# A routed transformer stack on one core: the routing turned and gathered in another order

## What was changed

The scores are turned behind head 1. The loads of `w_k`, `b_v`, `w_v` are issued behind the transfers of head 1, those of `w_o` and `ln2` behind head 3. HS has 257 columns, the last of which holds the score, so that one product of 257 columns takes the place of a product of 256 and one of 1. E is kept in ET and lives on; the rotary rows are made at the start of `routed_ffn` on TensorE, ahead of the turning of h, and copied by ScalarE; E is turned in place, four tiles at a time, behind units 4 to 7 of the gated layer. In the gated layer GpSimd adds the one and multiplies by up, ScalarE copies up out of PSUM, and VectorE keeps the reciprocal and the product with the gate.

```diff
--- before.py
+++ after.py
...
-        E = sb("b0_E", [P, NT, P])
+        E = K.ET
...
-            load_routed(sp, K, w, ROUTED_LOADS[1:9])
+            load_routed(sp, K, w, ROUTED_LOADS[1:4])
...
+                if h == 1:
+                    load_routed(sp, K, w, ROUTED_LOADS[4:7])
+                if h == 3:
+                    load_routed(sp, K, w, ROUTED_LOADS[7:9])
...
-            dve.wait_ge(s_g, 3)
-            dve.tensor_copy(K.ROPE[:], rope_ps[:]).then_inc(s_gc, 1)
...
-            for q in range(4):
-                act.wait_ge(s_et, q + 1)
-                act.activation(ET[:, 4 * q:4 * q + 4, :], et_ps[:, 4 * q:4 * q + 4, :], ACT.Copy).then_inc(s_etc, 1)
...
-                if h == 3:
+                if h == 1:
...
-                    pe.matmul(g_ps[:, b, 0:D], E[:, b * TB + i, :], HS[:, b * TB + i, :], start=(i == 0), stop=(i == TB - 1),
-                              skip_group_check=True)
-                for i in range(TB):
-                    ins = pe.matmul(g_ps[:, b, D:D + 1], E[:, b * TB + i, :], K.SCORE[:, b * TB + i:b * TB + i + 1],
-                                    start=(i == 0), stop=(i == TB - 1), skip_group_check=True)
+                    ins = pe.matmul(g_ps[:, b, 0:D + 1], E[:, b * TB + i, :], HS[:, b * TB + i, :], start=(i == 0),
+                                    stop=(i == TB - 1))
                 ins.then_inc(s_g, 1)
-            pe.wait_ge(K.s_loaded["rope_tab"], 16)
-            for k in range(2):
-                for b in range(B):
-                    for i in range(TB):
-                        ins = pe.matmul(rope_ps[:, k, b * P:(b + 1) * P], K.rope_tab[:, i, k * P:(k + 1) * P],
-                                        E[:, b * TB + i, :], start=(i == 0), stop=(i == TB - 1))
-            ins.then_inc(s_g, 1)
-
-            for q in range(4):
-                for t in range(4 * q, 4 * q + 4):
-                    ins = pe.transpose(et_ps[:, t, :], E[:, t, :], K.ident[:])
-                ins.then_inc(s_et, 1)
...
+            def one_more(u):
+                pool.wait_ge(s_eg, u + 1)
+                pool.tensor_scalar(e2[:, u % 2, :], e1[:, u % 2, :], 1.0, None, ALU.add).then_inc(s_one, 1)
+
+            one_more(0)
+            one_more(1)
+            for u in range(FF1 // P):
+                pool.wait_ge(s_gate, u + 1)
+                pool.wait_ge(s_up, u + 1)
+                pool.tensor_tensor(mT[:, u, :], e2[:, u % 2, :], sq[:, u % 2, :], ALU.mult).then_inc(s_m, 1)
+                if u + 2 < FF1 // P:
+                    pool.wait_ge(s_m, u + 1)
+                    one_more(u + 2)
...
+            dve.wait_ge(s_rot, 1)
...
-                gate, up = big[:, u % 4, 0:S], big[:, u % 4, S:2 * S]
-                dve.wait_ge(s_eg, u + 1)
-                c.link(dve.tensor_scalar(e2[:, u % 2, :], e1[:, u % 2, :], 1.0, None, ALU.add))
+                gate = big[:, u % 4, 0:S]
+                dve.wait_ge(s_one, u + 1)
                 c.link(dve.reciprocal(e2[:, u % 2, :], e2[:, u % 2, :]))
-                c.link(dve.tensor_tensor(e2[:, u % 2, :], e2[:, u % 2, :], gate, ALU.mult))
-                dve.tensor_tensor(mT[:, u, :], e2[:, u % 2, :], up, ALU.mult).then_inc(s_m, 1)
+                dve.wait_ge(s_up, u + 1)
+                dve.tensor_tensor(e2[:, u % 2, :], e2[:, u % 2, :], gate, ALU.mult).then_inc(s_gate, 1)
...
+            act.wait_ge(s_tab, 1)
+            act.activation(ROPE[:].rearrange("p k s -> p (k s)"), o_ps[:], ACT.Copy).then_inc(s_rot, 1)
...
+                act.activation(sq[:, u % 2, :], big[:, u % 4, S:2 * S], ACT.Copy).then_inc(s_up, 1)
+                if u >= 4:
+                    q = u - 4
+                    act.wait_ge(s_et, q + 1)
+                    act.activation(K.ET[:, 4 * q:4 * q + 4, :].rearrange("p t s -> p (t s)"), o_ps[:], ACT.Copy).then_inc(s_etc, 1)
...
+            pe.wait_ge(K.s_loaded["rope_tab"], 16)
+            for k in range(2):
+                for b in range(B):
+                    for i in range(TB):
+                        ins = pe.matmul(o_ps[:, k * S + b * P:k * S + (b + 1) * P], K.rope_tab[:, i, k * P:(k + 1) * P],
+                                        K.ET[:, b * TB + i, :], start=(i == 0), stop=(i == TB - 1))
+            ins.then_inc(s_tab, 1)
...
+                if u >= 4:
+
+                    q = u - 4
+                    pe.wait_ge(s_etc, q)
+                    for t in range(4):
+                        ins = pe.transpose(o_ps[:, t * P:(t + 1) * P], K.ET[:, 4 * q + t, :], K.ident[:])
+                    ins.then_inc(s_et, 1)
...
-    K.HS, K.ET = sb("HS", [P, NT, D]), sb("ET", [P, NT, P])
-    K.SCORE, K.SEL, K.NSEL = sb("SCORE", [P, NT]), sb("SEL", [P, NT]), sb("NSEL", [P, NT])
+    K.HS, K.ET = sb("HS", [P, NT, D + 1]), sb("ET", [P, NT, P])
+    K.SCORE, K.SEL, K.NSEL = K.HS[:, :, D], sb("SEL", [P, NT]), sb("NSEL", [P, NT])
```

More of the change, by code:

```diff
@@ L915, in route @@
 def route(nc, K, w):
-    HS, ET, SEL = K.HS, K.ET, K.SEL
+    HS, SEL = K.HS, K.SEL
     with ExitStack() as ctx:
@@ L935, in route @@
         s_ps = ps("b0_s", [P, NT, P])
-        et_ps = s_ps
         r_ps = ps("b0_r", [P, 512])
@@ L939, in route @@
         rope_ps = ps("b0_rope", [P, 2, S])
-        (s_st, s_mv, s_rstd, s_hs, s_sc, s_spr, s_srow, s_hit, s_tot, s_sel, s_rank, s_rc, s_e, s_et, s_etc, s_g, s_gc, s_pool,
+        (s_st, s_mv, s_rstd, s_hs, s_sc, s_spr, s_srow, s_hit, s_tot, s_sel, s_rank, s_rc, s_e, s_g, s_gc, s_pool,
          s_cst) = (
-            sem("b0_" + n) for n in "st mv rstd hs sc spr srow hit tot sel rank rc e et etc g gc pool cst".split())
+            sem("b0_" + n) for n in "st mv rstd hs sc spr srow hit tot sel rank rc e g gc pool cst".split())
         brow, s_brow, s_bt = sb("b0_brow", [H1 + KV1, 2, HD1]), sem("b0_brow_s"), sem("b0_bt")
@@ L1034, in _ @@
             with dve.Fori(0, NT) as t:
-                dve.tensor_scalar(HS[:, ds(t, 1), :], K.X[:, ds(t, 1), :], mv[:, ds(t, 1), 0], rstd[:, ds(t, 1)],
+                dve.tensor_scalar(HS[:, ds(t, 1), 0:D], K.X[:, ds(t, 1), :], mv[:, ds(t, 1), 0], rstd[:, ds(t, 1)],
                                   ALU.subtract, ALU.mult).then_inc(s_hs, 1)
@@ L1042, in _ @@
                     dve.wait_ge(s_sc, t - 1)
-                dve.scalar_tensor_tensor(out=prod[:, t % 2, :], in0=HS[:, t, :], scalar=1.0, in1=K.w_router[:],
+                dve.scalar_tensor_tensor(out=prod[:, t % 2, :], in0=HS[:, t, 0:D], scalar=1.0, in1=K.w_router[:],
                                          op0=ALU.mult, op1=ALU.mult, accum_out=K.SCORE[:, t:t + 1]).then_inc(s_sc, 1)
             dve.wait_ge(s_sc, NT)
-            dve.tensor_copy(spread[:], K.SCORE[:].rearrange("p (t a) -> p t a", a=1).broadcast_to([P, NT, P])).then_inc(s_spr, 1)
+            dve.tensor_copy(spread[:], K.SCORE.rearrange("p (t a) -> p t a", a=1).broadcast_to([P, NT, P])).then_inc(s_spr, 1)
             dve.wait_ge(s_cst, 1)
@@ L1220, in routed_ffn @@
         (s_sq, s_rs, s_h, s_tr, s_hT, s_qk, s_t, s_rope, s_v, s_vc, s_s, s_mx, s_nb, s_ex, s_rd, s_pn, s_pt, s_ptc, s_o, s_oc,
-         s_y, s_x1, s_gu, s_eg, s_dv, s_m, s_pool, s_out) = (
-            sem("b1_" + n) for n in ("sq rs h tr hT qk t rope v vc s mx nb ex rd pn pt ptc o oc y x1 gu eg dv m pool out").split())
+         s_y, s_x1, s_gu, s_eg, s_dv, s_m, s_pool, s_out, s_tab, s_rot, s_et, s_etc, s_up, s_one, s_gate) = (
+            sem("b1_" + n) for n in ("sq rs h tr hT qk t rope v vc s mx nb ex rd pn pt ptc o oc y x1 gu eg dv m pool out tab rot et etc up one gate").split())
         ctx.callback(sem.clear)
@@ L1438, in values @@
                     pe.wait_ge(s_oc, g)
+                else:
+                    pe.wait_ge(s_rot, 1)
                 for e in range(2):
@@ L1519, in outputs @@
                     t = g * GT + k
-                    dve.scalar_tensor_tensor(out=out[:, g % 2, k, :], in0=K.HS[:, t, :], scalar=K.NSEL[:, t:t + 1],
+                    dve.scalar_tensor_tensor(out=out[:, g % 2, k, :], in0=K.HS[:, t, 0:D], scalar=K.NSEL[:, t:t + 1],
                                              in1=y_ps[:, g % 2, k, :], op0=ALU.mult, op1=ALU.add).then_inc(s_o, 1)
```

## What the kernel has to compute

```python
scores = einsum('btd,d->bt', hidden, w_router)
_, idx = top_k(scores, 128)                     # of 1024 rows in each batch
idx = sort(idx); x = hidden[b, idx]; sel_scores = scores[b, idx]     # 256 rows in all
h = rms_norm(x) * ln1
q, k, v = h @ wq + bq, h @ wk + bk, h @ wv + bv                       # 16 and 8 heads of 128
q, k = rotary(q, pos=idx), rotary(k, pos=idx)
x1 = x + causal_attention(q, k, v) @ wo
h2 = rms_norm(x1) * ln2
processed = x1 + (silu(h2 @ w_gate) * (h2 @ w_up)) @ w_down
gate = sigmoid(sel_scores)
output = hidden with rows idx set to gate * processed + (1 - gate) * x
```

## Where the time went without the edit

| | us |
|---|---|
| median of 3 runs (lowest, highest) | 1893.35 (1891.57, 1896.76) |
| the profiled execution: its own time, its span | 1897.89, 1895.8 |
| routing stage: first and last row (VectorE L1018, ScalarE L1111) | 771.32 to 877.40 |
| routed layer: first row, start of the first turning of h on TensorE (L1249) | 880.45, 883.26 |
| gated layer on VectorE, 8 units: first (L1327) to last (L1330) | 1011.75 to 1035.05 |
| one unit: add one (L1327), reciprocal (L1328), times gate (L1329), times up (L1330) | 0.29, 1.75, 0.42, 0.42 |
| GpSimd, a product of 128x256 with 128x256 (L1265, mean) | 0.728 |
| GpSimd, 128x256 times a scalar (L1271, mean) | 0.480 |
| granted clock 770 to 822.79, 822.79 to 860, 860 to 900 | 0.67, 0.77, 0.87 |

### Its profile

How to read it: one execution, slowest core, us unless ns; L and a number is a source line. 1 busy time by engine, 2 the same in 40 slices (tenths; PEclk the granted TensorE clock), 3 DMA queues, 4 the chain that set the end, 5 groups by cost and what they waited for, 6 DMA issues and landing times. The chain is left out here.

```text
span 1895.8 us, 30332 instructions
## 1 busy us (share of the span) xinstructions
PE 1575.7 (83%) x8692; PEld 1041.7 (55%) x8692; DVE 1311.7 (69%) x3488; ACT 1084.2 (57%) x2339; POOL 1084.6 (57%) x1256
## 2 busy tenths in 40 slices
PE   4669999999999855358987389999999999989798
PEld 2413333333333314236565378888888888878566
DVE  4467777777777603561435589999999999994342
ACT  1105666666666641120040269999999999997241
POOL 5301465564554663100220469999999999985253
PEclk9858999999999977678998699999999999999899
DMA  3311001001010001660101000000000010000000
GB/s 119 124 34 32 22 19 34 17 24 28 18 31 21 2 1 45 230 205 10 51 39 45 1 1 1 1 1 1 1 1 1 1 45 1 1 1 1 1 23 23
DMA packets 39284, 59.53 MB, mean 31 GB/s; under 512 B 8808, under 2 KB 33280, under 8 KB 38272
## 3 DMA queue, kind: packets, MB, share of 16 engines
q1 hardware_dynamic: 39168, 58.14, 9.4%
HBM read 40.94 MB, written 16.78 MB: 30 GB/s over the span
## 5 line engine op out<-in xcount | busy, mean ns | idle before, releaser
L1877 POOL TENSOR_SCALAR c_R<-c_Z,c_negtau 128x256 f32<-128x256 f32 x519 | 589.1, 1172 | 50.7 <-DVE c_negtau L1946 29.0
L588 ACT ACTIVATE a_PT<-a_sc 128x512 f32<-128x512 f32 x576 | 316.2, 601 | 260.7 <-PE a_sc L653 258.2
L493 DVE TENSOR_REDUCE a_mpart<-a_nat 128x1 f32<-128x512 f32 (+3 forms) x640 | 378.0, 632 | 124.7 <-PE a_nat L620 78.6
L1832 ACT ACTIVATE c_R<-c_Z,c_negtau 128x256 f32<-128x256 f32 x1017 | 425.9, 517 | 3.3 <-DVE c_negtau L1946 1.7
L1913 DVE BATCH_NORM_STATS2 c_stat<-c_R 128x6 f32<-128x512 f32 x576 | 380.7, 678 | 1.3 <-ACT c_R L1832 1.3
L617 PE MATMUL a_nat<-KS,QS 96*128 96x512 bf16 (+3 forms) x768 | 253.6, 348 | 68.5 <-DVE a_mpart L493 35.9
L460 POOL TENSOR_SCALAR_AFFINE_SELECT a_PT<-a_PT 128x512 f32<-128x512 f32 x128 | 79.2, 638 | 267.1 <-ACT a_PT L588 267.1
L1749 PE MATMUL c_z<-mem,c_R 128*128 128x256 f32 x1024 | 231.5, 379 | 0.0
L653 PE MATMUL a_sc<-QS,KS 128*128 128x512 bf16 (+3 forms) x768 | 218.4, 330 | 3.1 <-ACT a_PT L588 2.3
L1749 PEld LDWEIGHTS c_z<-mem,c_R 128*128 128x128 f32 x1024 | 192.9, 190 | 25.4
L617 PEld LDWEIGHTS a_nat<-KS,QS 96*128 96x128 bf16 x768 | 74.5, 98 | 202.4 <-DVE a_mpart L493 162.5
(11 more groups left out here) (329 smaller groups left out, 2302.2 us busy)
## 6 DMA issues: line engine op xcount, KB each, us to landing
qk_parts<-a_parts SPq DMA_DIRECT2D x4, 1536.0 KB, 5.9
QS<-qk_parts SPq DMA_DIRECT2D x192, 32.0 KB
KS<-qk_parts SPq DMA_DIRECT2D x192, 32.0 KB
made<-m_made SPq DMA_DIRECT2D x24, 256.0 KB, 2.8
mem<-made SPq DMA_DIRECT2D x3, 2048.0 KB, 7.8
X<-in_L_attn_x_dram SPq DMA_DIRECT2D x1, 2048.0 KB, 8.4
ternary<-a_W_T SPq DMA_DIRECT2D x1, 2048.0 KB, 6.3
mem<-in_L_ffn_wq_dram SPq DMA_DIRECT2D x1, 2048.0 KB, 14.4
```

What stands on the lines that cost most here:

```text
L493: dve.tensor_reduce(mpart[:, b, j:j + cnt, i, k0 // 512], src, AX.X, ALU.max).then_inc(s_max, 1)
L588: act.activation(PT[:, n % 3, c, :], sc[:, u % 3, :], ACT.Exp, scale=SCALE0).then_inc(s_exp, 1)
L1832: act.activation(split(i, h) if r < NR else whole(i, h), Z[:, slot(i), h, :], ACT.Relu, bias=threshold(i, r, h)).then_inc(s_ra[r], 1)
L1877: pool.tensor_scalar(split(i, h) if r < NR else whole(i, h), Z[:, slot(i), h, :], threshold(i, r, h), 0.0, ALU.add, ALU.max).then_inc(s_rp ...
```

## Measured

The kernel now needs 1.5% less time.

The changed kernel takes 1865.53 us (median of 4 runs, 1864.71 to 1866.51) against 1894.81 us for the kernel before on the same chip (4 runs, 1891.57 to 1896.76): a ratio of 0.9847 with an interval of 0.983 to 0.9864, 29 us less.

A forecast was written before the change was run, and what follows sets the result against it. The prediction took a chain over several engines to bound the kernel, each move worth what it takes off that chain. Terms of 13 + 4 + 4 + 4 = 25 us saved gave 1868 us, range 1858 to 1881.

The forecast's parts named there:

- The sum: Whole kernel: ranks 13, gather 4, rotary rows 4 and gated layer 4 us, 25 us saved, all on the chain.
- The step on routing: Routing: counting ends near 830.5 us, then heads set the time, ending near 836; ranks about 13 us earlier, small new stall.
- The gather: Gather behind the ranks: loses two score products of 1.84 us, 3.7 us together, entered as 4 us.
- The rotary rows: From the gather's end to the turning of h: 11.4 us instead of 15.7, 4 us saved.
- The gated layer: Eight gated units: about 2.3 us of VectorE each instead of 2.9, VectorE barely the limit; 4 us saved.
- The way to the other side: Heads 4 and 6 stall 10 us or more each, rotary rows 15, units 3.2; ends near 1900 us; slower 0.02.

## Review

### Why the prediction was right

The forecast was 1868 us, between 1858 and 1881, and faster; measured were 1865.53 us and a ratio of 0.9847. The sum said 25 us; the stages of the two traces, counted from the first row of routing, give 27.9. That the two are so close is in part luck: the four terms of the sum came to 23.6 us, 1.4 less than forecast, TensorE's clock brought 4.9 us that the sum didn't have, and 0.6 went elsewhere.

**The main cause, 12.2 of the 27.9 us, is that the ranks of the selected rows start earlier, because two waits were shortened together.** Before, VectorE waited 22.65 us for the scores, which TensorE turned only behind head 3 of the memory layer's products, and then counted for 26 us; the counting ended 77.6 us into routing, 7.7 us after the last head. Behind head 1 the turning lets the counting start 17.4 us earlier (34.0 us into routing in place of 51.5), and it ends 5.7 us ahead of the heads. From there on the heads set the time, and they end 4.0 us earlier: their buffers waited 8.08 us for a transfer behind the routed layer's weights, now 5.7 us in two parts, and TensorE's clock falls less (0.95 granted from the end of head 1 to that of head 7, 0.87 before). With the turning alone put back behind head 3 the kernel took 1871.2 us, the ranks 4.9 us later; with the loads alone put back ahead of the heads' transfers 1872.0 us, the ranks 5.2 us later. So either edit without the other still brings the ranks about 7 us forward, and both 12, not 14: moving the loads serves the counting too, since head 3, behind which the scores were turned, no longer stands behind the stall at head 2 (the counting starts 7.4 us earlier by the loads alone). The same two edits alone in the kernel before gave 1881.0 us against 1893.7 (ratio 0.9937, 0.9915 to 0.996), with the ranks 11.8 us earlier. So 12 of the 28 us are theirs.

**The step on routing held in its outcome.** It said that the counting would end near 830.5 us, the heads near 836 and the ranks come 13 us earlier, with a small new stall. In the clock of the profile before (which began routing 4.86 us later) these were 831.4, 837.1 and 12.2 us; the new stalls are 3.74 and 1.98 us at heads 4 and 6. What was sized wrongly is the stall: most of the 8.08 us was to come back. Beyond the 1.3 to 1.4 us that ScalarE waits ahead of a head in any case, the stalls cost about 6.7 us before and 3.2 now, so about half came back. Still the heads behind head 1 took 33.0 us in place of 38.3; the rest stands beside the higher clock, which the step didn't name. Heads 0 and 1 ended 1.2 us later in this execution, as in some others with the same code up to there.

**The gather: 4 us forecast, 4.4 measured.** Two products of scores at 1.84 us each are gone, forecast at 3.7 us. With only the turning and the loads changed, and these products still there, the stretch from the ranks to the last gathered row was already 17.3 us in place of 18.2: 0.9 us came with the earlier ranks (the first 16 products with rows took 5.47 us in place of 6.40, at 0.66 of the clock in place of 0.56), and the other 3.5 with the rest of the change.

**The rotary rows: 4 us forecast, 3.4 measured.** They stay on the chain in their new place, and at 9.0 us they are even longer there, behind 3.38 us of idleness of TensorE and at 0.81 of the clock, than the 7.4 us of before at 1.00 (7.3 us when put back); what the move saves is the turning of E and its copy at the end of routing. With both put back there, the stretch from the last gathered row to the turning of h was 15.5 us in place of 12.2.

**The gated layer: 4 us forecast, 3.5 measured; its limit was named wrongly.** A unit takes 2.25 us in place of 2.9, as forecast (2.3). But VectorE was to stay just the limit, and it isn't quite: the loop over two units through ScalarE, GpSimd and VectorE takes 4.5 us and VectorE waits 0.15 to 0.20 us in every second unit for GpSimd. The term that was mis-sized is GpSimd's adding of the one: 0.85 us, where 0.48 was taken from another GpSimd operation of the same shape. With all of it back on VectorE the eight units took 23.71 us, as before, and the kernel 1872.7 us.

**What the sum left out is TensorE's clock, 4.9 us.** Before, TensorE was idle for 6.65 us ahead of the turning of h, between routing and the routed layer, and from there to the first rotated unit it was granted 0.50 of the full clock, 1.2 GHz: 5.84 us. Now the rotary rows run just ahead, the stretch is granted 1.00, 2.4 GHz, and takes 3.62 us. With the rotary rows and the turning of E put back at the end of routing it was 5.85 us at 0.50 again. The Trainium skill says on its page "TensorE: Matmul & The Clock Gate", in part 1, that "the default state is throttled, and activity releases the throttle"; the trace agrees, with 0.50 behind the 6.65 us of idleness and 1.00 behind the rotary rows.

The products with w_down behind the last gated unit show the same. Before, TensorE worked for 1.9 of the 7.5 us ahead of the last 18 of them, and these took 6.88 us at 0.60 of the clock; now shorter units and the turning of E keep it at work, and they take 4.15 us at 1.00. This needs both parts of the change: from the last gated product to the sum behind w_down it is 4.3 us with both, 6.6 with the turning of E back in routing, 6.0 with the arithmetic back on VectorE, and 7.0 before. The rows of before for the turning of h and for these products, and the window from the first gated exponential to the sum behind w_down:

```profile
883.26 1.12 PE L1249 MATMUL b_y<-ident,b_h 128*128 128x128 f32 x4 [6.65 <-DVE b_h L1237]
...
1035.10 6.88 PE L1480 MATMUL b_y<-w_down,b_mT 128*128 128x256 f32 x18 [1.68 <-DVE b_mT L1330]
```

```profile
core 0: us, PE busy (x) PEld busy (x) DVE busy (x) ACT busy (x) POOL busy (x), PEclk, DMA share, GB/s
1011.34:1042.09 30.75, 24.35 (x88) 18.93 (x87) 22.88 (x35) 3.16 (x9) 0.00 (x0) 0.80 0.00 0
```

That window is granted 0.80 of the clock before and 0.99 in the changed kernel.

**The way to the other side did not come about**: a stall of 10 us and more at heads 4 and 6, rotary rows of 15 us and gated units of 3.2 us were named; 3.74 and 1.98, 9.0 and 2.25 us were measured. The 0.8 us that the writing back of rows is longer lie in idle time at its two changes of stage. Ahead of it TensorE is idle for 5.35 us in place of 4.86, as in all four experiments on the changed kernel (5.35 or 5.36); behind it VectorE is idle for 3.67 us in place of 3.37, and 3.38 again with the gated arithmetic back on VectorE, so that this part comes with GpSimd's and ScalarE's new steps. Why a change of stage gets longer stays open.

### What to carry to other kernels

Where two engines' strands meet (here counting and the heads), price both ends after the edit: the gain of one strand stops where the other becomes last. Here the counting started 17 us earlier and the ranks came 12 us earlier; either edit alone was worth about 7. Work that has to stand on the chain anyway is best put where TensorE would sit idle just before short, dependent products: the work itself ran 1.6 us longer there in this case (9.0 us in place of 7.4), but what followed ran at twice the clock. When an operation moves to another engine, take its duration from a row with the same operation and kind of operand there, not from one with only the same shape.

### What the runs showed of the hardware that was not expected

On GpSimd the addition of a constant to 128x256 numbers (L1260, 0.85 us) is slower than a product of two such tensors (L1267, 0.73), and nearly twice as long as a product with a scalar from a tile (L1271, 0.48). The groups by line of the changed kernel in the gated layer (count; busy us, mean ns; idle before):

```profile
L1260 POOL TENSOR_SCALAR b_e<-b_e 128x256 f32<-128x256 f32 x8 | 6.8, 852 | 11.9 <-ACT b_e L1375 11.9
L1267 POOL TENSOR_TENSOR b_mT<-b_e,b_sq 128x256 f32<-128x256 f32 x8 | 5.8, 726 | 2.3 <-DVE b_e L1327 1.9
```

and of the kernel before in its attention:

```profile
L1271 POOL TENSOR_SCALAR b_prob<-b_prob,b_rden 128x256 f32<-128x256 f32 x16 | 7.7, 480 | 0.0
```

The addition of two tensors of this shape took 0.728 us as well: L1265, listed ahead as a product, is `ALU.add` in the kernel, so an addition as such isn't slow. The first of the eight additions of a constant takes 0.88 us while VectorE is idle, so it isn't VectorE that slows it. The Trainium skill's page "GPSIMD Engine Reference", section 4.1, has two-input operations about twice as slow on GpSimd as on VectorE and those with one input roughly at line rate. For two inputs this case agrees (0.73 us against 0.42 on VectorE); for one input it differs (0.85 us against VectorE's 0.29 for the same addition in the kernel before), and the measurement decides. Why the addition and the scaling differ was not tried; the two rows differ in more than the operation: the scaling reads its factor from a tile, multiplies a second time by 1.0 and writes in place, the addition takes a constant, has one step and writes to another tile.
